# A graph layer's scatter loop: the one-hot tiles built ahead of the gated products on VectorE

**Profile.** One profiled execution on the slowest core, in us unless ns is written; L12 is line 12 of the kernel. 1 busy time (PEld: TensorE's weight loads), 2 busy tenths in 40 slices (PEclk: granted clock), 3 DMA queues, 4 the chain that ended last, 5 costly groups with the idle time before them and its releaser, 6 DMA issues. The chain is left out here.

```text
span 808.2 us, 14595 instructions
## 1 busy us (share of the span) xinstructions
PE 776.4 (96%) x4564; PEld 672.5 (83%) x4565; DVE 519.8 (64%) x893; ACT 454.1 (56%) x805; POOL 454.7 (56%) x389
## 2 busy tenths in 40 slices
PE   4899999999999999999999989999999997999998
PEld 3678888888888888888888878888888886999998
DVE  4358755566655666665556567777787886856654
ACT  2444555544555544555544467777677675846662
POOL 1577777777777777777777435555444454200000
PEclk9899999999999999999999989999999998999999
DMA  7889999999999999999999977666565553013101
GB/s 215 236 267 348 339 331 327 329 338 345 330 342 323 329 336 342 328 344 327 325 331 342 345 258 248 218 227 239 205 211 209 208 185 106 1 28 103 53 26 33
DMA packets 66463, 201.50 MB, mean 249 GB/s; under 512 B 9842, under 2 KB 17586, under 8 KB 66434
## 3 DMA queue, kind: packets, MB, share of 16 engines
q1 hardware_dynamic: 40298, 118.13, 41.2%
q0 software_dynamic: 25024, 81.94, 30.7%
q10 hardware_dynamic: 1112, 1.06, 0.5%
HBM read 155.95 MB, written 45.14 MB: 249 GB/s over the span
## 5 line engine op out<-in xcount | busy, mean ns | idle before, releaser
L120 POOL DMA_INDIRECT pre<-table_dst,idx x157 | 173.5, 1105 | 49.6 <-issue 47.3
L462 POOL DMA_INDIRECT from_src<-table_src,idx x157 | 159.4, 1015 | 47.9 <-issue 47.3
L383 POOL TENSOR_TENSOR hvT_lo<-hv,hvT_hi 128x1024 fp32r<-128x1024 f32 x40 | 99.2, 2482 | 109.4 <-ACT hvT_hi L378 109.4
L646 PE MATMUL p_h<-eaT_hi,w_hi 128*128 128x512 f32 (+1 forms) x320 | 136.0, 425 | 1.7 <-DVE eaT_lo L555 1.7
L646 PE MATMUL p_h<-eaT_hi,w_lo 128*128 128x512 f32 (+1 forms) x320 | 126.4, 395 | 0.0
L646 PE MATMUL p_h<-eaT_lo,w_hi 128*128 128x512 f32 (+1 forms) x320 | 125.9, 393 | 0.0
L579 DVE TENSOR_TENSOR pre<-pre,from_src 128x512 f32<-128x512 f32 (+1 forms) x157 | 99.3, 693 | 34.4 <-DMA from_src<-table_src,idx 34.2
L598 DVE TENSOR_TENSOR h_lo<-h_full,h_hi 128x512 fp32r<-128x512 f32 (+1 forms) x80 | 54.2, 680 | 97.8 <-ACT h_full L525 97.5
L657 PEld LDWEIGHTS p_h<-ident,pre 128*128 128x128 f32 x628 | 77.4, 140 | 21.7 <-issue 1.0
L657 PE MATMUL p_h<-ident,pre 128*128 128x128 f32 x628 | 92.9, 272 | 0.2 <-DVE pre L579 0.2
L524 ACT ACTIVATE h_hi<-p_h 128x512 fp32r<-128x512 f32 (+1 forms) x78 | 45.9, 589 | 80.1 <-PE p_h L657 80.1
(11 more groups left out here) (237 smaller groups left out, 1695.7 us busy)
## 6 DMA issues: line engine op xcount, KB each, us to landing
h_val<-hv_st SPq DMA_DIRECT2D x40, 512.0 KB, 4.7
z_gate<-zg_st SPq DMA_DIRECT2D x40, 512.0 KB, 7.7
hv<-h_val SPq DMA_DIRECT2D x40, 512.0 KB, 4.4
gate<-z_gate SPq DMA_DIRECT2D x40, 512.0 KB, 3.4
ea<-in_edge_attr_dram SPq DMA_DIRECT2D x39, 512.0 KB, 7.0
raw<-in_L_ffn_W_dram SPq DMA_DIRECT2D x16, 512.0 KB, 4.6
pre<-table_dst,idx POOLq DMA_INDIRECT x157, 6.3
from_src<-table_src,idx POOLq DMA_INDIRECT x157, 5.9
```

Source lines behind the costliest of these rows:

```text
L120: pool.indirect_dma_start(pre[b][0:n, t, :], None, table_dst, bass.IndirectOffsetOnAxis(ap=idx[b][0:n, t:t + 1], axis=0)).then_inc(got_dst ...
L383: nc.gpsimd.tensor_tensor(hvT_hl[b % 2][1][:], hv[b][:], hvT_hl[b % 2][0][:], ALU.subtract).then_inc(hv_lo, 1)
L462: pool.indirect_dma_start(from_src[b][0:n, t, :], None, table_src, bass.IndirectOffsetOnAxis(ap=idx[b][0:n, T + t:T + t + 1], axis=0)).the ...
L646: last = nc.tensor.matmul(p_h1[c][:, 0:w], w1_hl[wp][:, k, c * P:(c + 1) * P], eaT_hl[par][dp][:, k, 0:w], start=n == 0, stop=alone and n ...
```

**Timings so far.**

| what | value |
|---|---|
| time, median of 3 runs | 812.1 us (811.93 to 813.8) |
| the profiled execution | 810.18 us, span 808.2 us |
| busy over the whole span | TensorE 776.4 us (96%), VectorE 519.8 us (64%), ScalarE 454.1 us (56%), GpSimd 454.7 us (56%) |
| 500 to 520 us (a stretch of the changed stage) | TensorE 20.00 us, VectorE 14.13 us, granted clock 1.00 |
| 560 to 580 us (with a boundary group) | TensorE 19.14 us, VectorE 17.16 us, granted clock 1.00 |

**Computes.**

```python
N = 625; E = 20000; F = 256                 # nodes, edges, features; dst is sorted
h = jnp.concatenate([x[dst], x[src], edge_attr], axis=1)
gate = jax.nn.sigmoid(_bn(jax.nn.silu(h @ W1f + b1f) @ W2f + b2f, g_int, beta_int))
msg = gate * (jax.nn.silu(h @ W1m + b1m) @ W2m + b2m)
agg = jax.ops.segment_sum(msg, dst, num_segments=N)
...
x = x + relu(x_ln + _bn(agg, g_bn, beta_bn))
x = x + mixture_of_8_experts(layernorm(x))  # top 2 of 8, weighted
```

**Patch.** In each step of VectorE's loop, the one-hot tiles of group g + 1 are issued ahead of the two messages of group g + 1 instead of behind them. The load of the flags stays where it was, in front of both.

```diff
                         if not (last and b == 3):
 
                             dve.load(flags, active[:, bass.ds((g + 1) * NT, NT)])
-                            for j in range(KF):
-                                message(j, g + 1, (b + 1) % 4, LAST if last and b == 2 else G)
                             if last and b == 2:
                                 one_hot(g + 1, (b + 1) % 2, LAST, 1)
                             else:
                                 one_hot(g + 1, (b + 1) % 2)
+                            for j in range(KF):
+                                message(j, g + 1, (b + 1) % 4, LAST if last and b == 2 else G)
```

**Effect.** With the tiles ahead of the messages the kernel takes 829.28 us (median, 826.56 to 830.05) against 812.27 us (811.93 to 813.8): ratio 1.02, 95% interval 1.0173 to 1.0226, or 17.0 us more. The kernel is slower; whether by more or less than 2% the interval leaves open. Measured in the profiled executions from VectorE's first messages to its first copy out of `p_agg`, the changed stage grew from 192.0 us (481.92 to 673.92) to 208.5 us (484.37 to 692.84): 16.5 us, nearly all of the difference. The two profiled executions differ by 18.9 us in span; the other 2.4 us lie ahead of the stage, where nothing was changed and where its start also scatters in the experiments' profiles, from 481.4 to 484.7 us.

The account below looks back on a forecast made before the run. TensorE, gapless at about 4.63 us a group, bounds the stage until the loop transposes, copy, low parts, messages becomes the limit. 29 x 0.75 = 22 us, less some 2 us, gives +20 us: 832 us, 8 times in 10 between 816 and 843.

Parts of the forecast that it names:

- The main cause: VectorE's sequencer: flag loads occupy it until the messages; tile and five branches queue behind, lengthening the loop by 0.8 us a group.
- TensorE has no gap in a steady group: TensorE, about 482 to 673 us: transposes follow products at once; gain only in 5 waits for VectorE, 4.0 us.
- The gap in front of the messages is issue and not the gate: VectorE before the messages: the 0.74 us is register loads of the flags, not a wait for data that could hide a tile.
- The size of the delay: VectorE's messages start 0.9 us later in the first range of nodes, 1.6 us in the last, 1.1 us on average.
- The slack: TensorE's transposes, second half: they need the messages by about 506.5 us, messages end at 506.20: 0.3 us to spare.
- One group in four loses about nothing: VectorE's load of the flags: one group in four seems to have a shorter load and about no loss.
- The boundary groups give back some 2 us: Groups in which TensorE waits for VectorE: the new order gains some 2 us there.
- The sum: Changed stage: 29 x 0.75 = 22 us lost, less some 2 us from boundary groups: +20 us.
- The way to the other side: VectorE's gap is a wait for the gate, hides the tile; boundary waits vanish: about 809.5 us (chance of faster: 0.09).

**Why the prediction was right.**

Forecast was 832 us, with a loss of 0.75 us in 29 of 39 groups; measured were 829.28 us, 17.0 us more than before for 20 forecast. The mechanism was the one forecast, but several of its terms were off and partly made up for each other, so that the sum came nearer than its parts. Step by step:

**The main cause.** The register load of the group's five flags holds VectorE's sequencer for 1.2 us after the low parts are released, and everything behind it in program order starts later. Before the change these were the messages, which just had room for it. The change put five branches and a one-hot tile behind the load and ahead of the messages, so the messages started 3.17 us instead of 2.03 us after the low parts, and the loop through TensorE, ScalarE and VectorE grew from 4.63 us to 5.28 us a group. It takes both: the load alone in front of the messages had room before the change, and the branches and the tile alone have room once the load is elsewhere. It is shown by moving the load alone: with the tiles ahead of the messages and the load at the head of the step, the kernel took 808.4 us, 21 us less than the changed kernel and 3.7 us less than before it. With the load halved to 0.59 us by another address it took 813.8 us. How the loss would split between branches and tile without the other is not shown: with five extra branches ahead of the messages in the old order the kernel took 834.5 us and with one extra tile 830.5 us, but in both the real tiles then ran into GpSimd's instruction. The Trainium skill, "DMA: Bandwidth & Descriptors", section "Latency and other measured facts", gives `tensor_load` a floor of about 600 ns; this trace agrees with its 0.59 us loads, while three in four here took twice that.

**TensorE has no gap in a steady group, so there is nothing to gain there.** Right: moving the load ahead in the old order took VectorE's gap away and left the time at 812.46 us.

**The gap in front of the messages is issue and not the gate.** Right, against the name in the row. The load's own row, 503.4 to 504.6 us, shows it outright, and so does the gap's vanishing with the load moved. ScalarE's second sigmoid of the group ended at 504.63 us, the last event before the messages at 504.79 us, which is how the row came to name it; the first message needed only the first sigmoid.

**The size of the delay.** The forecast had 0.9 us for the first range of nodes and 1.6 us for the last. Measured were 1.14 us (3.17 - 2.03) in the first range, about as much in the second and third, and 1.55 us in the last: there the messages started 3.36 us after the low parts (674.84 to 678.20 us), and 1.81 us in the same group before (658.99 to 660.80 us). So the last range was right and the first too small by 0.24 us. In the first range the tile (513.65 to 514.33 us) runs while the sequencer is in the branches behind it, and the branches set the time: five of them start within 0.7 to 0.8 us. The Trainium skill, "Advanced Engine Details and Errata", section "Control Flow Timing", has about 108 ns for a compare-and-branch. The rows here differ and decide: 49 to 67 ns for the branch itself, but about 0.2 us from the start of one to the start of the next.

**The slack.** 0.3 us was read from the weight loads of the transposes; it was 0.5 us (1.14 us later, 0.65 us lost). From the messages to the next low parts it took 2.11 us after the change (514.61 to 516.72), so with TensorE's 4.63 us for a group the messages may start up to 2.5 us after the low parts, and they had started 2.03 us after. In the first ranges delay and slack were both too small by 0.2 us, and the two errors cancel; that is luck. The loss of a steady group with a long load was 0.65 us in the first ranges and 0.84 us in the last (5.47 - 4.63), for 0.75 us forecast (the forecast's own 1.1 less 0.3 would be 0.8).

**One group in four loses about nothing.** Not quite: its load is short (0.59 us), but it lost 0.23 us (4.86 - 4.63). On the other hand the long-load group right behind it took 5.10 to 5.16 us in the first ranges, less than the 5.28 us of the others.

**The boundary groups give back some 2 us.** It was more: TensorE's waits for low parts in the stage went from 4.9 us to 1.4 us, 3.5 us, since the tiles of a boundary group no longer ran into GpSimd's instruction (3.46 us for two tiles before, 1.27 us after).

**The sum.** Taken from the timelines, from each row of low parts to the next, the 39 steps grew by 16.6 us in all. Of these, 23 steps with a long load and away from a boundary lost 14.5 us (0.63 us each), eight with a short load 1.8 us, and the eight next to the four boundaries 0.3 us together, 45.3 us before and 45.6 us after. The forecast had counted most of the last among its 29 groups: 22 us of loss less 2 us, where it was 16.3 us and nearly nothing.

**The way to the other side,** that the tile hides in the gap and the boundary groups gain (809.5 us), is what the kernel does once the gap is free for it: 808.4 us with the load moved. The idea behind the change was sound; the gap it meant to fill was already taken by something that isn't counted as busy.

**What to carry to other kernels.**

Idle time of an engine in front of an instruction isn't free for other work until it is known what its sequencer does in it: register loads and branches are not counted as busy, and a row that names a releaser names only what ended last. Before putting data-dependent branches ahead of something on a tight loop, move the load of the registers they test to where the engine waits anyway. And a reordering that fails for such a reason may be worth its gain once that reason is removed: here 17 us slower became 3.7 us faster (half a per cent) by moving one line.

**What the runs showed of the hardware.**

- A load of five 32-bit registers from SBUF took 1.18 to 1.21 us on VectorE in three groups of four and 0.59 us in the fourth; on TensorE it was 1.24 and 0.58 us. With the groups 20 bytes apart the short ones were those whose group number is a multiple of 4, an offset that is a multiple of 16 bytes; an offset that is a multiple of 8 and not of 16 (group 6, 120 bytes) was among the long ones. With 32 bytes between groups all 39 on VectorE took 0.58 to 0.60 us. That the offset sets it is shown; the address at which the tile itself begins isn't. One load is left unexplained: VectorE's first, ahead of the loop and at offset 0, took 0.84 to 0.85 us in every run.
- Branches and register loads take time that no busy share shows: with the load behind the low parts, VectorE stood idle for 35.2 us in front of the tiles, and for 0.5 us with the load ahead of them.
- A tile whose two inputs lie in SBUF and which starts while GpSimd's instruction runs lasts until that one has ended and 0.5 us longer: 2.4 us on the median with five branches put ahead of the messages in the old order, for 0.67 us alone. The Trainium skill, "SBUF — State Buffer", section "Who interferes with whom", says that such a VectorE instruction contends with a GpSimd instruction that reads SBUF, and calls the ports that they share an exclusive lock; the traces agree. In the changed kernel most tiles kept clear of it (median 0.68 us).
